# Another order for the last pair's V, a bank for each product, and the last norms on three engines

**Profiler page.** The page is one execution under the profiler, slowest core; times in us unless marked ns, Lnnn a source line. Parts: engine busy times, 40 slices in busy tenths (PEclk is TensorE's granted clock), DMA queues, the critical chain, the costliest instruction groups (busy, mean ns, idle before and its releaser), DMA issues.

```text
span 864.6 us, 19898 instructions
## 1 busy us (share of the span) xinstructions
PE 842.7 (97%) x5800; PEld 808.5 (94%) x5800; DVE 726.8 (84%) x1802; ACT 629.4 (73%) x1647; POOL 619.7 (72%) x699
## 2 busy tenths in 40 slices
PE   8999999999999999999999999999999999999994
PEld 5889999999999999999999999999999999999994
DVE  6978888888888888888888888888888888888874
ACT  6557867777767777777777777777777777877766
POOL 1888777778777778777777777777777777777441
PEclk9999999999999999999999999999999999999997
DMA  7124343444343344343344343334343344344223
GB/s 274 53 82 161 115 150 113 128 134 158 109 151 115 128 127 158 109 154 117 123 127 158 111 156 125 112 127 158 117 150 125 111 130 155 128 140 129 85 81 123
DMA packets 54585, 112.52 MB, mean 130 GB/s; under 512 B 4256, under 2 KB 12448, under 8 KB 54432
## 3 DMA queue, kind: packets, MB, share of 16 engines
q1 hardware_dynamic: 54272, 111.69, 39.7%
q10 hardware_dynamic: 288, 0.52, 0.2%
HBM read 78.64 MB, written 33.55 MB: 130 GB/s over the span
## 4 chain that ended last, share of the span: by engine, by line
PE 78%; DVE 7%; issue 5%; ACT 5%; POOL 3%; DMA 2%; SPq 0%; ACTq 0%; DVEq 0%; POOLq 0%
PE banks L279 67%; PE banks L494 11%; DVE v_lo L862 3%; ACT expd L645 3%; DVE p_lo L987 2%; DMA wkt_raw<-in_wkt 1%; DMA wqt_raw<-in_xt 1%; POOL wr_lo L1184 0%; DVE row_inv L981 0%; ACT xo_hi L547 0%; ACT squares L666 0%; DMA adj_in<-in_adjt 0%; POOL wt L1289 0%; DVE xo_lo L862 0%; SPq L235 0%
## 5 line engine op out<-in xcount | busy, mean ns | idle before, releaser
L279 PE MATMUL banks<-xo_hi,m_hi 128*128 128x256 f32 (+1 forms) x884 | 250.1, 283 | 1.2 <-DVE m_lo L862 1.2
L279 PE MATMUL banks<-xo_hi,m_lo 128*128 128x256 f32 (+1 forms) x884 | 250.1, 283 | 0.0
L279 PE MATMUL banks<-xo_lo,m_hi 128*128 128x256 f32 (+1 forms) x884 | 250.0, 283 | 0.0
L279 PE MATMUL banks<-wy_hi,xo_hi 128*128 128x384 f32 (+1 forms) x528 | 177.8, 337 | 3.2 <-DVE wy_lo L862 1.6
L1184 POOL TENSOR_TENSOR wy_lo<-yt,wy_hi 128x384 fp32r<-128x384 f32 (+2 forms) x93 | 95.3, 1024 | 115.1 <-ACT wy_hi L612 73.6
L279 PE MATMUL banks<-wy_hi,xo_lo 128*128 128x384 f32 (+1 forms) x528 | 177.5, 336 | 0.0
L279 PE MATMUL banks<-wy_lo,xo_hi 128*128 128x384 f32 (+1 forms) x528 | 176.8, 335 | 0.0
L279 PEld LDWEIGHTS banks<-xo_hi,m_hi 128*128 128x128 f32 x884 | 166.6, 188 | 4.3 <-issue 1.6
L1184 POOL TENSOR_TENSOR xo_lo<-raw,xo_hi 128x768 fp32r<-128x768 f32 x120 | 168.3, 1402 | 0.0
L279 PEld LDWEIGHTS banks<-xo_hi,m_lo 128*128 128x128 f32 x884 | 166.3, 188 | 0.6
L279 PEld LDWEIGHTS banks<-xo_lo,m_hi 128*128 128x128 f32 x884 | 166.2, 188 | 0.7
(11 more groups left out here) (121 smaller groups left out, 1911.4 us busy)
## 6 DMA issues: line engine op xcount, KB each, us to landing
x_in<-in_x SPq DMA_DIRECT2D x64, 512.0 KB, 4.1
out_y<-x_in SPq DMA_DIRECT2D x63, 512.0 KB, 3.0
raw<-in_xt SPq DMA_DIRECT2D x62, 512.0 KB, 3.4
adj_in<-in_adjt SPq DMA_DIRECT2D x64, 128.0 KB, 2.1
wqt_raw<-in_wqt SPq DMA_DIRECT2D x4, 256.0 KB, 5.2
w_raw<-in_w SPq DMA_DIRECT2D x1, 1024.0 KB, 10.4
wkt_raw<-in_wkt ACTq DMA_DIRECT2D x2, 256.0 KB, 4.4
wkt_raw<-in_wkt SPq DMA_DIRECT2D x2, 256.0 KB, 6.8
```

Of the source, the lines that this page charges most:

```text
L279: last = nc.tensor.matmul(to, lt[:, c, :], rt[:, c, :], start=opens and c == n == 0, stop=c == 1 and n == 2, skip_group_check=not opens)
```

**Timings so far.**

- time, median of three runs (lowest to highest): 866.44 us (866.34 to 866.47)
- profiled execution: its own time, its span: 866.36 us, 864.6 us
- busy share of the span: TensorE, VectorE, ScalarE, GpSimd: 97%, 84%, 73%, 72%
- TensorE busy in 850 to 854 us, 854 to 858 us, 858 to 865 us: 0.60, 2.93, 0.00 us
- granted TensorE clock in the same stretches: 0.84, 0.50, 0.50

**Task.**

```python
def gnn(feature, graph, weight, wq, wk):          # feature 128x128x512, graph 128x128x128
    output = einsum('bni,io->bno', feature, weight)
    q = einsum('bni,io->bno', feature, wq)
    k = einsum('bni,io->bno', feature, wk)
    alpha = einsum('bno,bmo->bnm', q, k)
    alpha = maximum(alpha, 0.0) * (graph != 0)
    alpha = softmax(alpha, axis=1)
    return einsum('bnm,bmo->bno', alpha, output)

x = layernorm(x + gnn(x, adj, weight, wq, wk), axis=-1)   # x 128x128x512, eps 1e-5
```

**Patch.** For pair 63 the products are made in the order A11, S1, A12, A22, S2, S4, S3; A12 still adds to A11, and every other product opens a bank of its own (three of them in the banks that held Y). Attention of pair 62 stands behind all seven. The sums are formed in another order, with one sum more, and the high and low parts of V's last three blocks are split in two steps. Attention of pair 63 goes into V's first two banks, and its second graph waits for the second step alone. The normalise of pair 61 moves from ScalarE to GpSimd, that of pair 62 to VectorE, and that of pair 63 is shared: graph 0 on ScalarE as before, graph 1 on VectorE, which also computes its mean and squares.

```diff
+LAST_PRODUCTS = (A11, S1, A12, A22, S2, S4, S3)
+LAST_NTH = {k: n + 1 for n, k in enumerate(LAST_PRODUCTS)}
...
+        last_attended = v_a, v_b
+        last_p_hi, last_p_lo = xo_hi0[:, 0, :, 0:P], xo_lo0[:, 0, :, 0:P]
...
@@ SyncE
-            for k in range(4):
+            for k in range(3):
                 half(rounds - 1, k)
-            half(rounds, 0)
+            for i in range(2):
+                sp.wait_ge(last_normalised[i], 1)
+                sp.dma_start(out_q[pairs - 3 + i, :, :, :], x_in[1 + i][:, :, :]).then_inc(stored[1 + i], 16)
             for b in range(2):
-                sp.wait_ge(normalised, pairs + b)
+                sp.wait_ge(last_normalised[2 + b], 1)
...
@@ TensorE
+            def last_half():
+                q, group = pairs - 1, rounds * 2 - 2
+                n = q - FIRST
+                pe.wait_ge(y_c11_lo, n + 1)
+                pe.wait_ge(y_lo_done, group * 3 + 2)
+                pe.wait_ge(v_c11_lo, n)
+                v_product(A11, 1, 1, v_a, opens=True)
+                pe.wait_ge(v_c12, n)
+                pe.wait_ge(y_dc21_lo, group + 1)
+                v_product(S1, 1, 1, v_c, opens=True)
+                pe.wait_ge(v_s1, n + 1)
+                pe.wait_ge(y_lo_done, group * 3 + 3)
+                v_product(A12, 1, 1, v_a)
+                v_product(A22, 1, 1, y_a, opens=True)
+                pe.wait_ge(v_c21, n)
+                pe.wait_ge(alpha_added, n)
+                v_product(S2, 1, 1, v_b, opens=True)
+                pe.wait_ge(y_c21, n + 1)
+                v_product(S4, 1, 1, y_b, opens=True)
+                pe.wait_ge(y_c12, n + 1)
+                v_product(S3, 1, 1, y_c, opens=True)
+                attend(rounds - 1, 2)
+                pe.wait_ge(p_lo_done, q + 1)
+                pe.wait_ge(last_c11_lo, 1)
+                pe.wait_ge(masked_done, q + 1)
+                pe.wait_ge(last_u2, 1)
+                for b in range(2):
+                    pe.wait_ge(last_v_lo, b + 1)
+                    cols = slice(b * d, (b + 1) * d)
+                    terms = [(last_p_hi, v_hi[1]), (last_p_hi, v_lo[1]), (last_p_lo, v_hi[1])]
+                    for t, (p, v) in enumerate(terms):
+                        last = nc.tensor.matmul(last_attended[b], p[:, b, :], v[:, cols], start=t == 0, stop=t == 2)
+                    last.then_inc(attn_done, 1)
...
-            attend(rounds, -1)
+            last_half()
...
@@ ScalarE
+            q, n, r = pairs - 1, pairs - 1 - FIRST, rounds - 1
+            v_rest(r, 2)
+            act.wait_ge(v_done, n * EACH + LAST_NTH[A11])
+            act.wait_ge(v_rest_lo, n - 1)
+            nc.scalar.copy(vt[1][:, 1, :], v_cols(v_a, 1)).then_inc(v_s1, 1)
+            exponent(r, 2)
+            act.wait_ge(v_done, n * EACH + LAST_NTH[S1])
+            act.wait_ge(alpha_added, n)
+            nc.scalar.copy(alpha_part[:, :], alpha_cols(v_c, 1)).then_inc(alpha_copied, 1)
+            p_high(r, 2)
+            act.wait_ge(v_done, n * EACH + LAST_NTH[A12])
+            act.wait_ge(attn_done, q * 2 - 2)
+            nc.scalar.copy(v_hi[1][:, 0:HALF], v_cols(v_a, 1)).then_inc(v_c11_hi, 1)
+            square(r, 1)
+            exponent(r, 3)
+            act.wait_ge(inv_done, q + 1)
             for b in range(2):
-                one = slice(b, b + 1)
-                act.wait_ge(residual_done, pairs * 2 - 1 + b)
-                act.wait_ge(offset_done, pairs - 2)
-                nc.scalar.activation(neg_mean[1][:, one], x_sum[1][:, one], ACT.Copy, scale=-1.0 / d).then_inc(mean_done, 1)
-                act.wait_ge(mean_done, pairs + b)
-                nc.scalar.activation(squares[:, b, :], x_in[3][:, b, :], ACT.Square, bias=neg_mean[1][:, one],
-                                     accum_out=square_sum[1][:, one]).then_inc(squared, 1)
-            for b in range(2):
-                one = slice(b, b + 1)
-                act.wait_ge(offset_done, pairs + b)
-                nc.scalar.activation(x_in[3][:, b, :], x_in[3][:, b, :], ACT.Identity, bias=offset[1][:, one],
-                                     scale=rstd[1][:, one]).then_inc(normalised, 1)
+                last = nc.scalar.activation(last_p_hi[:, b, :], expd[:, b, :], ACT.Identity, scale=row_inv[:, b:b + 1])
+            last.then_inc(p_hi_done, 1)
+            act.wait_ge(last_c12, 1)
+            nc.scalar.copy(v_hi[1][:, HALF:d], vt[1][:, 0, :]).then_inc(last_v_hi, 1)
+            act.wait_ge(last_c21, 1)
+            act.wait_ge(last_c22, 1)
+            nc.scalar.copy(v_hi[1][:, d:2 * d], vt[1][:, 1:3, :].rearrange("p k n -> p (k n)")).then_inc(last_v_hi, 1)
+            square(r, 2)
+
+            one = slice(0, 1)
+            act.wait_ge(residual_done, q * 2 + 1)
+            act.wait_ge(offset_done, q - 1)
+            nc.scalar.activation(neg_mean[1][:, one], x_sum[1][:, one], ACT.Copy, scale=-1.0 / d).then_inc(mean_done, 1)
+            act.wait_ge(mean_done, q + 1)
+            nc.scalar.activation(squares[:, 0, :], x_in[3][:, 0, :], ACT.Square, bias=neg_mean[1][:, one],
+                                 accum_out=square_sum[1][:, one]).then_inc(squared, 1)
+            act.wait_ge(offset_done, q + 1)
+            nc.scalar.activation(x_in[3][:, 0, :], x_in[3][:, 0, :], ACT.Identity, bias=offset[1][:, one],
+                                 scale=rstd[1][:, one]).then_inc(last_normalised[2], 1)
...
@@ VectorE
+            q, n, r = pairs - 1, pairs - 1 - FIRST, rounds - 1
+            row_max(r, 2)
+            v_rest_low(r, 2)
+            divide(r, 2)
+            p_low(r, 2)
+            mask_first(r, 3)
+            dve.wait_ge(v_done, n * EACH + LAST_NTH[A22])
+            dve.wait_ge(alpha_copied, n + 1)
+            add(masked[:, 1, :], alpha_cols(y_a, 1), alpha_part[:, :]).then_inc(alpha_added, 1)
+            dve.wait_ge(alpha_added, n + 1)
+            keep(1, masked[:, 1, :], 1).then_inc(masked_done, 1)
+            row_max(r, 3)
+
+            p1, u2, u3 = vt[1][:, 1, :], vt[1][:, 0, :], vt[1][:, 2, :]
+            dve.wait_ge(v_s1, n + 1)
+            dve.wait_ge(v_done, n * EACH + LAST_NTH[S2])
+            add(u2, v_cols(v_b, 1), p1).then_inc(last_u2, 1)
+            dve.wait_ge(last_u2, 1)
+            dve.wait_ge(v_done, n * EACH + LAST_NTH[S3])
+            add(u3, v_cols(y_c, 1), u2).then_inc(last_u3, 1)
+            add(u2, v_cols(v_c, 1), u2).then_inc(last_u5, 1)
+            divide(r, 3)
+            dve.wait_ge(last_u5, 1)
+            add(u2, v_cols(y_b, 1), u2).then_inc(last_c12, 1)
+            dve.wait_ge(last_u3, 1)
+            add(p1, v_cols(y_a, 1), u3).then_inc(last_c21, 1)
+            dve.wait_ge(last_c21, 1)
+            add(u3, v_cols(v_c, 1), u3).then_inc(last_c22, 1)
+            low(v_lo[1][:, 0:HALF], v_cols(v_a, 1), v_hi[1][:, 0:HALF]).then_inc(last_c11_lo, 1)
+            dve.wait_ge(p_hi_done, q + 1)
             for b in range(2):
-                dve.wait_ge(squared, pairs + b)
-                nc.vector.tensor_scalar(var_eps[1][:, b:b + 1], square_sum[1][:, b:b + 1], 1.0 / d, EPS, ALU.mult, ALU.add
-                                        ).then_inc(var_done, 1)
+                last = nc.vector.scalar_tensor_tensor(out=last_p_lo[:, b, :], in0=expd[:, b, :], scalar=row_inv[:, b:b + 1],
+                                                      in1=last_p_hi[:, b, :].bitcast(F32), op0=ALU.mult, op1=ALU.subtract)
+            last.then_inc(p_lo_done, 1)
+            variance(r, 1)
+            dve.wait_ge(last_v_hi, 1)
+            low(v_lo[1][:, HALF:d], vt[1][:, 0, :], v_hi[1][:, HALF:d]).then_inc(last_v_lo, 1)
+            dve.wait_ge(last_v_hi, 2)
+            low(v_lo[1][:, d:2 * d], vt[1][:, 1:3, :].rearrange("p k n -> p (k n)"), v_hi[1][:, d:2 * d]).then_inc(last_v_lo, 1)
+            residual(r, 2)
+            dve.wait_ge(x_loaded[3], rounds * 16)
+            dve.wait_ge(mean_done, q - 1)
+            for b in range(2):
+                dve.wait_ge(attn_done, q * 2 + b + 1)
+                nc.vector.scalar_tensor_tensor(out=x_in[3][:, b, :], in0=last_attended[b], scalar=0.0, in1=x_in[3][:, b, :],
+                                               op0=ALU.add, op1=ALU.add, accum_out=x_sum[1][:, b:b + 1]
+                                               ).then_inc(residual_done, 1)
+            variance(r, 2)
+
+            one, batch = slice(1, 2), x_in[3][:, 1, :]
+            dve.wait_ge(residual_done, pairs * 2)
+            dve.wait_ge(offset_done, q - 1)
+            nc.vector.tensor_scalar(neg_mean[1][:, one], x_sum[1][:, one], -1.0 / d, 0.0, ALU.mult, ALU.add).then_inc(last_mean, 1)
+            dve.wait_ge(last_mean, 1)
+            nc.vector.tensor_scalar(batch, batch, neg_mean[1][:, one], 0.0, ALU.add, ALU.add).then_inc(last_centred, 1)
+            dve.wait_ge(last_centred, 1)
+            nc.vector.scalar_tensor_tensor(out=squares[:, 1, :], in0=batch, scalar=1.0, in1=batch, op0=ALU.mult, op1=ALU.mult,
```

(47 more changed lines are left out.)

**After the run.** The edit hardly moved the run time (-0.16%).

The changed kernel takes 865.27 us (median of 20 runs, 864.66 to 866.21); the kernel before, run beside it, takes 866.54 us (median of 20). That is 1.27 us less; the ratio is 0.9984 with a 95% interval of 0.9977 to 0.9991. The gain is clear of the noise, and under 0.2%.

The account below looks back on a forecast made before the run. It took the chain from the last A22 through the last attention to the last store as the bound; 1.7 us saved, about 0.3 us and 0.2 us lost, put as 1.0 us less: 865.4 us, range 864.3 to 866.4 us.

Parts of the forecast that it names:

- the saving on the last attention: Pair 63's last attention was to start near 853.0 us instead of 854.75 us, 1.7 us earlier.
- the losses behind it: Behind the last residual, VectorE's normalising was to take back about 0.3 us and the last two stores 0.2 us.
- 0.3 us lost to the new norms: Behind the last residual VectorE normalises three tiles of 512 columns, which was to take back about 0.3 us.
- 0.2 us to the stores: Later stores of pairs 61 and 62 were to run into the last two, lengthening their 2.0 us by 0.2 us.
- the first one: In the last 20 us, the chain from the last A22 through the last attention to the last store sets the end.
- A22 moves ahead by the length of S2, S3 and an attention: These come after A22: attention 1.50 us, products some 0.7 us each; row maximum from 851.13 to about 848.0 us.
- VectorE's list as what eats part of it: One more sum, V's split and pair 62's residual queue on VectorE, so not all 3.1 us reach the last attention.
- the early row maximum: Pair 63's row maximum was to come 3.1 us earlier, with the last attention gaining 1.7 us of that.
- The half clock of the last attention: Pair 63's attention would probably still run at the half clock that its 0.80 us matmul showed before.
- the feared way to slower: GpSimd's pair 61 normalises stretch to over 3 us each, holding back later roots: 867.5 us; chance of slower 0.07.

**Why the prediction was right, and which of its steps were not.**

The forecast was 865.4 us and the measured time is 865.27 us. That the size came out so close is luck: the saving on the last attention and the losses behind it were both forecast too small, and the errors cancel. Its terms were 1.7 us saved at the attention (1.6 us at the last residual), 0.3 us lost to the new norms and 0.2 us to the stores; they sum to 1.1 or 1.2 us, and the forecast put 1.0 us without naming the difference. At the last residual the traces show 2.84 us saved, behind it 0.64 and 0.97 us lost, which leaves 1.23 us.

The main cause of the gain is the two parts acting together. The end is set by the later of two chains, and each part shortens one of them. The first chain is pair 63's last attention, residual and norm. The new order of pair 63's products, with attention of pair 62 behind all of them, brings pair 63's last residual 2.84 us forward (12.99 us against 15.83 us behind the pair's first product). The second chain is pair 62's squares, root and normalise, behind which pair 63's norm stood in ScalarE's list. The norms spread over three engines take pair 62's normalise out of the way: the last normalise ends 5.21 us behind the start of pair 62's squares, and not 8.13 us (as before, and with the order alone). With the order alone the kernel took 867.10 us, with the norms alone 867.17 us, both slower than the 866.30 us of the kernel before that ran beside them; with both it is 1.27 us faster.

The step that failed is the first one: that the chain from the last A22 through the last attention set the end before. It did not. In the chain of waits before, the end runs through pair 63's row maximum and softmax, but there it leaves for pair 62's squares, which stood next in ScalarE's list (853.90 us), and goes on through pair 62's root and normalise and then pair 63's norm. Pair 63's first residual was in at 857.24 us and waited 0.88 us for ScalarE. So the saving on the attention was not the gain minus some losses: with the old norms it was worth nothing, and it made pair 62's squares 0.64 us later, since pair 62's residual had moved behind the splits of V in VectorE's list.

That A22 moves ahead by the length of S2, S3 and an attention was right (2.85 us by the traces), and so was VectorE's list as what eats part of it, though pair 62's residual, counted into that list ahead of the attention, stands behind the splits of V there. The row maximum came 3.40 us earlier (3.1 us forecast), the last attention 2.07 us (1.7 us forecast). But the early row maximum was credited with it, and TensorE's last products decide: with attention of pair 62 put back ahead of S2, and the row maximum as early as before (5.03 us behind the first product, against 5.14 us), the last attention came 1.52 us later, pair 62's squares 1.53 us later, and the kernel took 866.72 us, 1.69 us more than the whole change by the runs of before beside each.

The half clock of the last attention was forecast, and it made no difference to the last normalise where it was seen. In the profiled execution the clock was still full (matmuls of 0.40 us, a granted clock of 1.00 in 850 to 854 us); in the run that left out pair 62's store it was half (0.59 to 0.63 us), the last residual ended 0.41 us later, and the last normalise ended at 17.23 us against 17.24 us. VectorE waits for pair 62's squares in either case. So 0.41 us of the 2.84 us belong to the clock of that execution and not to the new order. Over the 20 executions, the nine whose mean granted clock was 0.994 or 0.995 have a median of 865.28 us, the eleven at 0.996 or 0.997 one of 865.27 us; the mean does not say where in the span the clock was lower, so this is only a hint.

The terms behind the last residual were too small, and the first had the wrong cause. The new norms take back 0.64 us (0.3 us forecast, for three tiles normalised on VectorE). Of that, 0.60 us is VectorE waiting for ScalarE's squares of pair 62 before it starts pair 63's mean. With the norms alone, where it does not wait, the stretch from the last residual to the last normalise was 3.62 us, and 3.61 us before the change, so moving the norms took nothing back by itself. The stores take back 0.97 us (0.2 us forecast): the last normalise is followed by 3.54 us instead of 2.57 us. With pair 62's 512 KB store left out this was 3.09 us; so the three stores that now end together cost each other time, as the forecast had it, about half of it from that one store. The other 0.5 us is the last store queueing behind the one before it, by the busy share of the DMA engines: they were nearly idle (0.04) between the last two stores before, and full without a gap after. No run changed that alone.

GpSimd's two normalises, the feared way to slower, took 0.77 us each (forecast 2.1 us, from a 256-column operation at 1.1 us that reads integers). They ended at 855.1 us, well before the root of pair 62 was wanted at 855.96 us.

**What to carry to other kernels.**

Where several engines share a tail, follow the chain of waits from the end before crediting a gain to the longest idle gap: TensorE's wait of 4.16 us ahead of the last attention was the most visible one and not what set the end. Two changes that each shorten one of two parallel chains can both look useless alone; time them together before dropping them. Moving work so that it finishes at the same moment also makes its stores land at the same moment, and here that cost almost half of what had been gained up to the last normalise (0.97 us of 2.20 us).

**What the runs showed of the hardware.**

GpSimd's small product of two columns (mean times root) took 0.19 to 0.20 us in all its 63 executions before the change. In the changed kernel it took 0.51 us in the one that runs beside VectorE's squares of 512 columns; the same product for one column took 0.37 us beside VectorE's normalise, and 0.19 us before. These are the pairs in the timeline of the changed kernel:

```profile
856.50 0.69 DVE L1304 SCALAR_TENSOR_TENSOR squares<-x_in 128x512 f32<-128x512 f32 x1
856.73 0.51 POOL L1386 TENSOR_TENSOR offset<-neg_mean,rstd 128x2 f32<-128x2 f32 x1
...
857.30 0.99 DVE L1316 TENSOR_SCALAR x_in<-x_in,rstd,offset 128x512 f32<-128x512 f32 x2
...
857.97 0.37 POOL L1469 TENSOR_TENSOR offset<-neg_mean,rstd 128x1 f32<-128x1 f32 x1
```

The Trainium skill, in SBUF — State Buffer, section "Who interferes with whom", says that a VectorE instruction with two inputs in SBUF contends with a GpSimd instruction that reads SBUF; the squares read the same tile twice, and the 0.51 us beside 0.19 us agree with it. The same product for pair 61 ran beside VectorE's residual, which reads one of its two tiles from PSUM, and took 0.20 us (853.31 us). The normalise reads one tile, so that sentence does not cover the 0.37 us, whose cause stays open. Only the 0.37 us lies on the chain to the end, where it costs 0.18 us.
